# Penalty and group matrices on VectorE, GpSimd's work ordered behind yn, and the first layer's weights loaded first

### What does this kernel compute?

```python
# block 0, seven layers (adj with its diagonal set to 1)
q = x @ W_attn[l].T + b_attn[l]
s = (sigmoid(q @ x.T) + 1e-5 * eye) * adj
s = s / sum(s, axis=-1)
x = relu(relu((s @ x) @ W0[l].T + b0[l]) @ W1[l].T + b1[l]) + x0
...
return x @ Wf.T + bf
# block 1: e = leaky(src_i + dst_j); masked_e = where(adj > 0, e, -9e15)
# attention = softmax(masked_e); out = attention @ h
# block 2, five groups of the first 25 nodes
A = adj_g + eye; deg = sum(A, axis=-1); dinv = where(deg == 0, 0, deg ** -0.5)
norm_adj = dinv[:, :, None] * A * dinv[:, None, :]
out = relu(norm_adj @ (x @ W) + b)          # twice for each group, then a weighted sum
# block 3: h = layernorm(x) * gamma + beta; out = relu(adj @ h @ W_rel + b_rel + h @ W_root)
```

### What does the change do?

The penalty goes from GpSimd to VectorE, one batch at k = 12 ahead of y_norm, the other at k = 13 behind it. The group matrices are made on VectorE at k = 3 to 11 of the first pair, with masks of the full 50 x 50 blocks, and only the pow and one product stay on GpSimd; their transposes on TensorE move from k = 4, 6, 8, 10 to k = 11, 12, 13. GpSimd waits in each half for yn of the half, and its other work is ordered anew. Of the weights only layer 0 is loaded ahead of the second batch and of adjT.

```diff
-        start_loads = [(ident[:], t["ident"]), (bq[:], t["bq"]), (wqT[:], t["wqT"]),
-                       (w0T[:], t["w0T"])]
-        first_loads = [(w1T[:], t["w1T"]), (b0[:], t["b0"]), (b1[:], t["b1"]),
+        start_loads = [(ident[:], t["ident"]), (bq[:], t["bq"]), (wqT[:, 0], t["wqT"][:, 0]),
+                       (w0T[:, 0], t["w0T"][:, 0])]
+        first_loads = [(w1T[:, 0], t["w1T"][:, 0]), (b0[:], t["b0"]), (b1[:], t["b1"])]
+        layer_loads = [(wqT[:, 1:], t["wqT"][:, 1:]), (w0T[:, 1:], t["w0T"][:, 1:]),
+                       (w1T[:, 1:], t["w1T"][:, 1:]),
                        (wfT[:], t["wfT"]), (bf_rows[:], t["bf_rows"])]
...
+                    if n == LANES:
+                        pe.wait_ge(layers_loaded, layers_value)
...
-                    if p == 0 and k in (4, 6, 8, 10):
-                        norm_transposes((k - 4) // 2, "TR")
+                    if p == 0 and k in (11, 12, 13):
+                        norm_transposes(k - 11, "TR")
+                    if p == 0 and k == 13:
+                        norm_transposes(3, "ATT")
...
                 load_x(0)
-                load_x(1)
                 for to, src in start_loads[2:]:
                     sp.dma_start(to, src).then_inc(start_loaded, 16)
+                load_x(1)
                 for to, src in first_loads:
                     sp.dma_start(to, src).then_inc(first_loaded, 16)
                 load_adjT(1)
+                for to, src in layer_loads:
+                    sp.dma_start(to, src).then_inc(layers_loaded, 16)
...
                 def half(p, k):
-                    now, q = LANES * (p - 1), LANES * (p - 2)
-                    if p >= 1 and k in (1, 2):
-                        inverse_std(LN_ATT, now + k - 1)
+                    n = STEPS * p + k
+                    now, q, following = LANES * (p - 1), LANES * (p - 2), LANES * (p + 1)
+                    if n:
+                        pool.wait_ge(yn_ready, 2 * n)
+                    if p >= 1 and k < LANES:
+                        inverse_std(LN_ATT, now + k)
...
-                    if k == 13:
-                        for a in range(LANES):
-                            penalty(LANES * p + a)
+                        add_final_bias(following + 1)
+                    if p == 0 and k == 8:
+                        group_inverse()
...
+                def penalty(m):
+
+                    a = m % LANES
+                    dve.wait_ge(adjN_loaded[a], 16 * (m // LANES + 1))
+                    ts(adjN[a][:], adjN[a][:], 0.0, NEG_INF, ALU.is_le, ALU.mult)\
+                        .then_inc(pen_ready, 1)
...
+                def group_blocks(i):
+
+                    if i == 0:
+                        dve.wait_ge(consts_loaded, consts_value)
+                    for q in (2 * i, 2 * i + 1):
+                        tt(adj_blocks[:, G * q:G * q + G, :],
+                           adj25[:, q:q + 1, :].to_broadcast([R, G, R]),
+                           eye50[:].rearrange("p (g m) -> p g m", g=1).to_broadcast([R, G, R]),
+                           ALU.add).then_inc(self_ready, 1)
+                    for q in (2 * i, 2 * i + 1):
+                        blocks = adj_blocks[:, G * q:G * q + G, :]
+                        dve.wait_ge(self_ready, 4 * i + q % 2 + 1)
+                        tt(blocks, blocks, gmask[:], ALU.mult).then_inc(self_ready, 1)
...
+                    if k == 12:
+                        penalty(LANES * p)
...
-                    if p == 0 and k == 2:
+                    if k == 13:
+                        penalty(LANES * p + 1)
+                    if p == 0 and k in (3, 4, 5, 6):
+                        group_blocks(k - 3)
+                    if p == 0 and k in (7, 8):
+                        group_sums(k - 7)
+                    if p == 0 and k == 8:
                         group_degrees()
-                    if p == 0 and k in (4, 6, 8, 10):
-                        norm_columns((k - 4) // 2)
+                    if p == 0 and k in (10, 11):
+                        scale_rows(k - 10)
+                    if p == 0 and k in (11, 12, 13):
+                        norm_columns(k - 11)
+                    if p == 0 and k == 13:
+                        norm_columns(3)
```

More of the change, by code:

```diff
@@ L67, in build @@
         fw = sb("fw", [D, G])
-        gmask = sb("gmask", [R, G, GN])
-        eye25 = sb("eye25", [R, GN])
-        block_mask = sb("block_mask", [R, LANES, GN])
+        gmask = sb("gmask", [R, G, R])
+        eye50 = sb("eye50", [R, R])
         node_mask = sb("node_mask", [D, G, GN])
-        adj25 = sb("adj25", [R, PAIRS, GN])
+        adj25 = sb("adj25", [R, PAIRS, R])
         w_rel = sb("w_rel", [D, D])
@@ L136, in build @@
         fusedT = sb("fusedT", [D, R])
-        adj_self = adj3[0][0:R].rearrange("p c n -> p (c n)")[:, 0:GQ * GN]\
-            .rearrange("p (q g m) -> p q g m", q=PAIRS, g=G)
         adj_blocks = adj3[1][0:R].rearrange("p c n -> p (c n)")[:, 0:GQ * R]\
@@ L184, in y_out @@
             return Y[0:P, c // 2, (c % 2) * (D + 1):(c % 2 + 1) * (D + 1)]
-        start_loaded, first_loaded, consts_loaded = (sem("start_loaded"), sem("first_loaded"),
-                                                     sem("consts_loaded"))
+        start_loaded, first_loaded, layers_loaded, consts_loaded = (
+            sem("start_loaded"), sem("first_loaded"), sem("layers_loaded"), sem("consts_loaded"))
         x_loaded = [sem(f"x_loaded{a}") for a in range(LANES)]
@@ L218, in build @@
         self_ready, deg_step, deg_ready = sem("self_ready"), sem("deg_step"), sem("deg_ready")
-        dinv_ready, scaled_ready, blocks_ready = (sem("dinv_ready"), sem("scaled_ready"),
-                                                  sem("blocks_ready"))
+        dinv_ready, blocks_ready = sem("dinv_ready"), sem("blocks_ready")
         fuse_step, fmax_ready, fexp_ready = sem("fuse_step"), sem("fmax_ready"), sem("fexp_ready")
@@ L227, in build @@
         h1_ready, xh_ready, hn_ready = sem("h1_ready"), sem("xh_ready"), sem("hn_ready")
-        start_loads = [(ident[:], t["ident"]), (bq[:], t["bq"]), (wqT[:], t["wqT"]),
-                       (w0T[:], t["w0T"])]
-        first_loads = [(w1T[:], t["w1T"]), (b0[:], t["b0"]), (b1[:], t["b1"]),
+        start_loads = [(ident[:], t["ident"]), (bq[:], t["bq"]), (wqT[:, 0], t["wqT"][:, 0]),
[3 more added lines that the diff above has]
+                       (w1T[:, 1:], t["w1T"][:, 1:]),
                        (wfT[:], t["wfT"]), (bf_rows[:], t["bf_rows"])]
         const_loads = [
-            (adj25[:], t["adj25"]), (eye25[:], t["eye25"]), (gmask[:], t["gmask"]),
-            (block_mask[:], t["block_mask"]), (w_l1T[:], t["w_l1T"]),
+            (adj25[:], t["adj25"]), (eye50[:], t["eye50"]), (gmask[:], t["gmask"]),
+            (w_l1T[:], t["w_l1T"]),
             (w_aug[:, 0:D], t["w_l1"]), (a_rep[:], t["a_rep"]), (w1g[:], t["w1g"]),
@@ L248, in build @@
         first_value = 16 * len(first_loads)
+        layers_value = 16 * len(layer_loads)
         consts_value = 16 * len(const_loads)
@@ L431, in norm_transposes @@
                     to = fill(("normT", i), bank)
-                    pe.wait_ge(blocks_ready, 1)
+                    pe.wait_ge(blocks_ready, i // 2 + 1)
                     for j in range(2 * G):
@@ L794, in add_final_bias @@
                         .to_broadcast([P, C, D]), ALU.add).then_inc(bf_ready, 1)
[L796 to L801, removed]
                 def add_hidden(m):
@@ L818, in hidden_relu, with group_inverse @@
                         .then_inc(hid_ready, 1)
[L820 to L831, removed]
+                def group_inverse():
                     pool.wait_ge(deg_ready, 1)
@@ L837, in normalise_groups @@
                         .then_inc(dinv_ready, 1)
[L838 to L848, removed]
@@ L849, in normalise_groups @@
-                    ins.then_inc(blocks_ready, 1)
-                def half(p, k):
-                    now, q = LANES * (p - 1), LANES * (p - 2)
-                    if p >= 1 and k in (1, 2):
-                        inverse_std(LN_ATT, now + k - 1)
+                def half(p, k):
+                    n = STEPS * p + k
[4 more added lines that the diff above has]
+                        inverse_std(LN_ATT, now + k)
+                    if p >= 2 and k == 2:
+                        inverse_std(LN_OUT, q)
@@ L855, in half @@
                     if p >= 2 and k == 3:
-                        inverse_std(LN_OUT, q)
+                        add_hidden(q)
                     if p >= 2 and k == 4:
-                        add_hidden(q)
                         inverse_std(LN_HID, q)
-                    if p < LAST and k == 6:
-                        inverse_std(LN_IN, LANES * (p + 1))
-                    if p >= 2 and k == 7:
+                    if p < LAST and k == 5:
+                        inverse_std(LN_IN, following)
@@ L863, in half @@
+                    if p >= 2 and k == 6:
```

(60 more changed lines are left out.)

### What does the profiler show before the change?

How to read it: one execution, slowest core, us unless ns; L and a number is a source line. 1 busy time by engine, 2 the same in 40 slices (tenths; PEclk the granted TensorE clock), 3 DMA queues, 4 the chain that set the end, 5 groups by cost and what they waited for, 6 DMA issues and landing times.

```text
span 1600.4 us, 23404 instructions
## 1 busy us (share of the span) xinstructions
PE 1463.1 (91%) x8762; PEld 1079.6 (67%) x8762; DVE 1046.1 (65%) x2846; ACT 796.1 (50%) x1380; POOL 295.9 (18%) x290
## 2 busy tenths in 40 slices
PE   5899799988999799997999889997999979998775
PEld 3566467765677577775777667775777757775674
DVE  3465767666677667766677666766677676767552
ACT  2344246543666346653475535663456534655342
POOL 1710300122001310204111210113011041013111
PEclk9999899998999899998999999998999989999977
DMA  5300100021001110012000210011100110001100
GB/s 155 113 1 1 49 9 1 1 85 54 1 27 54 41 52 1 34 57 73 16 24 12 86 58 1 33 42 47 58 1 34 51 56 27 14 20 51 63 14 13
DMA packets 44406, 61.27 MB, mean 38 GB/s; under 512 B 2179, under 2 KB 43656, under 8 KB 44296
## 3 DMA queue, kind: packets, MB, share of 16 engines
q1 hardware_dynamic: 43503, 58.72, 10.7%
q10 hardware_dynamic: 793, 1.07, 0.2%
HBM read 55.48 MB, written 4.10 MB: 37 GB/s over the span
## 4 chain that ended last, share of the span: by engine, by line
PE 85%; DVE 8%; POOL 3%; SPq 2%; ACT 1%; issue 1%; DMA 0%; DVEq 0%
PE Y L348 23%; PE L L338 22%; PE M L365 7%; DVE yn L1200 6%; PE Z L327 6%; PE M L322 6%; PE L L425 3%; PE M L357 3%; PE L L506 3%; PE L L416 2%; PE L L460 1%; SPq L719 1%; PE L L451 1%; PE L L491 1%; PE L L380 1%; PE L L502 1%
## 5 line engine op out<-in xcount | busy, mean ns | idle before, releaser
L338 PE MATMUL L<-qT,xT 128*125 128x500 f32 x896 | 448.7, 602 | 0.0
L348 PE MATMUL Y<-zaug,S 125*125 125x129 f32 x3584 | 415.5, 273 | 0.0
L348 PEld LDWEIGHTS Y<-zaug,S 125*125 125x125 f32 x3584 | 405.7, 187 | 0.0
L1184 DVE TENSOR_TENSOR S<-S,adjT 125x500 f32<-125x500 f32 x448 | 306.6, 701 | 150.4 <-ACT S L933 143.2
L933 ACT ACTIVATE S<-L 125x500 f32<-125x500 f32 x448 | 254.1, 586 | 54.0 <-PE L L338 53.7
L1191 DVE SCALAR_TENSOR_TENSOR ysum<-zaug,Y 125x258 f32<-125x258 f32 x224 | 96.8, 432 | 224.5 <-PE Y L348 224.5
L338 PEld LDWEIGHTS L<-qT,xT 128*125 128x125 f32 x896 | 154.7, 194 | 104.9 <-issue 88.8
L940 ACT ACTIVATE tT<-M,b 128x500 f32<-128x500 f32 x112 | 75.8, 677 | 283.1 <-PE M L357 283.1
L1200 DVE TENSOR_SCALAR yn<-ysum,yrec 125x128 f32<-125x128 f32 x448 | 197.7, 561 | 7.9
L782 POOL TENSOR_TENSOR rstd<-var_eps,neg_half 125x4 f32<-125x4 f32 x64 | 65.2, 1019 | 616.3 <-DVE var_eps L1148 616.3
L357 PE MATMUL M<-ident,yn 125*128 125x125 f32 x448 | 90.8, 285 | 73.5 <-DVE yn L1200 73.3
(11 more groups left out here) (170 smaller groups left out, 1513.9 us busy)
## 6 DMA issues: line engine op xcount, KB each, us to landing
adjT<-in_adjT SPq DMA_DIRECT2D x17, 976.6 KB
adjN<-in_adj SPq DMA_DIRECT2D x16, 976.6 KB
adj<-in_adjT SPq DMA_DIRECT2D x14, 976.6 KB
X<-in_x SPq DMA_DIRECT2D x16, 250.0 KB
out_x<-X SPq DMA_DIRECT2D x14, 250.0 KB
adjT<-in_adjT ACTq DMA_DIRECT2D x1, 976.6 KB
w1g<-in_w1g SPq DMA_DIRECT2D x1, 640.0 KB
w2g<-in_w2g SPq DMA_DIRECT2D x1, 640.0 KB
```

The source lines that it names most:

```text
L338: mm(LOGIT[c], x_of(n)[:, chunk(c)], qT[:], start=True, stop=True)\
L348: ins = mm(y_out(ic), S[:, jc, chunk(ic)], zaug[a][:, jc, :], start=(jc == 0), stop=(jc == C - 1))
L1184: tt(S[:, c, :], S[:, c, :], adjT[m % LANES][m // LANES % 2][0:P, c, :], ALU.mult).then_inc(S_ready, 1)
```

### How long did it take before?

| | before |
|---|---|
| time, median of 3 | 1600.43 us |
| the profiled execution, its own time | 1602.17 us |
| its span | 1600.4 us |
| TensorE busy | 1463.1 us (91%) |
| VectorE busy | 1046.1 us (65%) |
| ScalarE busy | 796.1 us (50%) |
| GpSimd busy | 295.9 us (18%) |
| mean granted TensorE clock | 0.957 |
| yn, 448 operations | 197.7 us; 273 ns least, 286 ns median, 6968 ns most |
| pairs of yn in the chain of waits of 5.8 to 7.2 us each | 15, beginning at 170.77, 178.20, 352.18, 359.36, 535.61, 541.96, ... 1287.69, 1294.04, 1451.73 us |

### What did the forecast say?

The prediction took TensorE to bound the kernel, busy 1463.1 of 1600.4 us. Its terms summed as 1600 - 87 - 7 - 6 - 3 + 9 = 1506 us, with 1490 to 1524 us eight times in ten.

### Faster or slower?

Change in run time: -6.6%.

The changed kernel takes 1497.2 us, the median of 4 runs (1493.18 to 1498.99), against 1600.47 us before (1600.16 to 1602.38): a ratio of 0.9345, 95% interval 0.9325 to 0.9366 (the quotient of the two medians is 0.9355, inside that interval). About 103 us are gone. The kernel before, run seven times more beside the experiments, took 1603.13 us in the median (1597.67 to 1603.18 us, and once 1638.80 us in a slower state, a run that no ratio uses).

The account below looks back on a forecast made before the run.

Parts of the forecast that it names:

- The penalties' overlap: At the ends of pairs of batches, GpSimd's penalties hold up VectorE's yn while TensorE waits; 87 us removed.
- The group matrices: In the first pair TensorE waits for GpSimd's group matrices; about 7 us go, 3 us charged with a constants' wait.
- The loads: At the start, smaller weight loads let TensorE begin some 9 us earlier, until adjacency tiles bind; 6 us gained.
- GpSimd's other work off yn: GpSimd's work other than penalties and group matrices, kept off yn, gives perhaps 3 us.
- VectorE's penalties: Penalties added on VectorE, 1.5 to 2 us each, 16 times, about 28 us of work; 6 us charged.
- The reversed case of 1608 us: VectorE's penalties take 6.9 us each ahead of yn and masks, constants' wait in VectorE's order; about 1608 us, slower 0.02.

### Why was the prediction right, and where its terms were off?

The forecast was 1506 us with a range of 1490 to 1524; 1497.2 us were measured. It said that GpSimd's penalties hold up VectorE's yn at the end of each pair of batches while TensorE waits. That holds: with the penalty alone moved to VectorE the kernel took 1506.79 us, a ratio of 0.9403, against 0.9345 for the whole change, and the steps at the ends of the pairs became 96.4 us shorter. This is the main cause. (A step is the time between two starts of uT, an output that ScalarE writes once for each layer of each batch.) Term by term:

- The penalties' overlap, 87 us forecast: 96.4 us measured. The idle time was read well, 9.5 us at seven places; the loss behind it was mis-sized. I had put 2 us for the lower clock. With the penalty alone moved, TensorE's busy time in those steps fell by 25.1 us, about 3.1 us at each of eight places; the other 71.3 us were idle time. The first two pairs cost 14 us each in place of 11.5, with a longer second step.
- The group matrices, 7 us forecast: 10.3 us in the two steps where they stood. Their new place gave back 1.5 us in one step of the first pair and 0.7 in the next, where 3 us had been charged.
- The loads, 6 us forecast: none of it was seen in the time. With the order of loads alone the kernel took 1601.94 us in its one run, and its first uT came 0.3 us earlier than in the trace of the kernel before. Over six traces the first uT came at 36.7 to 39.7 us with the old order and at 36.4 to 36.8 us with the new one, so a gain of up to 3 us in some executions isn't excluded. The wrong step was to count an earlier first matmul as an earlier first step: the second batch's x, in TensorE's program order, held the logits (2.7 us of a lead of 8.8 us were left there), and those then ran at a granted clock of 0.61.
- GpSimd's other work off yn, 3 us forecast: none seen. In the steps without a penalty or group work the two traces agree to 0.02 us from the third step of pair 1 on. None of its 72 short pows of about 1 us overlapped a yn in the kernel before.
- VectorE's penalties, 28 us of work of which 6 us charged: 19.0 us of work, 1.18 us each, and no step longer for it. The estimate took four times a row of 500 columns at 491 ns; the 2000 columns went 1.7 times as fast as that, and why isn't shown here. VectorE was idle ahead of most of its sums and masks. The reversed case of 1608 us, which was given without a sum, supposed 6.9 us each.
- Behind the last layer the changed kernel took 1.2 us longer (98.0 against 96.8 us), which I hadn't counted. It is no sign of the change: this part took 92.4 to 99.5 us over six traces, 93.3 us with the changed kernel's penalties back on GpSimd, and the granted clock in it ranged from 0.82 to 0.74.

By these the sum is 96.4 + 10.3 - 2.2 - 1.2 = 103.3 us, where 94 were forecast. Part of the nearness is luck: 9 us of gains for loads and GpSimd's other work that weren't seen were nearly made up by 9.4 us more at the penalties, and the 6 us charged for VectorE's penalties weren't spent.

What the forecast didn't see at all is that no other engine was needed. With the penalty left on GpSimd in its old place but cut into four operations of 125x500, the kernel took 1505.01 us (ratio 0.9401), as fast as with VectorE's penalty. The changed kernel with its penalties back on GpSimd as whole operations, each begun right behind yn, one in each half, took 1506.28 us (0.9409). The fault of the kernel before was one undivided operation of 6.93 us beginning just ahead of a yn that TensorE was waiting for.

The Trainium skill, page "SBUF — State Buffer", section "Who interferes with whom", says that VectorE in a mode with two ports, which a tensor_scalar on SBUF can enter, and GpSimd exclude each other: whoever comes first has the pair of ports for the whole instruction. For yn against the penalty the trace agrees: two yn begun at 535.61 us lasted 5.79 us, to within 0.2 us of the penalty's end. That it is one instruction that is waited for and not the queue is what the kernel with the penalty cut in four shows: a pair of yn took 0.75 us there, ending 0.14 us behind the piece that was under way, with three more to come in that penalty. That it is the whole instruction isn't borne out by that kernel: 28 yn ran at their usual 0.29 us inside a piece that GpSimd had begun before them, where the rule would have had them wait for its end. For other operations too the traces show less than that rule, which is told below.

### What carries over to other kernels?

Where a VectorE operation on the critical path shows a median of 0.3 us and a longest of 7 us, look at what GpSimd has under way at that moment. Before moving that work to another engine, cut it into pieces or begin it right behind the critical operation. What a cut buys depends on where the critical operation falls beside a piece. Here the four pieces alone gave nine tenths of the whole change's gain (0.9401 against 0.9345). Whole operations begun right behind yn saved about 84 of the 96.4 us at the ends of the pairs, since they still held up masks. Either leaves VectorE's free time for something else. An earlier first matmul is worth nothing if the next item of that engine's program order still waits, and a pause costs more than its length: here 71.3 us of pauses brought 25.1 us of slower matmuls with them.

### What did the runs show of the hardware that was not expected?

A short GpSimd operation holds up VectorE only in parts of its span. With the penalty cut into operations of 125x500, 1.88 us each, yn that began between 0.02 us before and 0.28 us after the start of one ended 0.68 us after that start, 28 that began 0.46 to 1.11 us after it took their usual 0.29 us, and those that began 1.29 to 1.60 us after it ended at 1.96 to 2.04 us, just behind it. What GpSimd does in these parts isn't shown. The uncut operation of 6.93 us let none of the yn that met it through.

The pow of the group matrices on GpSimd doesn't exclude VectorE as the penalty does. The timeline of the kernel before, in the first pair:

```profile
48.69 9.49 POOL L833 TENSOR_TENSOR dinv<-deg,neg_half 50x40 f32<-50x40 f32 x1 [1.83 <-DVE deg L1332]
...
54.88 0.48 DVE L1200 TENSOR_SCALAR yn<-ysum,yrec 125x128 f32<-125x128 f32 x2
```

Two yn lie in the middle of a 9.49 us pow and take their usual 0.48 us, as do two more at 56.66 us. Length alone is thus no sign of danger; this pow has 40 columns only, the penalty 2000. Whether it is the columns or the kind of operation that counts wasn't tried.

Masks are held up for a part of a penalty only. In the last pair of the kernel before:

```profile
1459.55 6.93 POOL L800 TENSOR_SCALAR adjN<-adjN 125x2000 f32<-125x2000 f32 x1 [1.10 <-DMA adjN<-in_adj]
1460.55 4.57 DVE L1184 TENSOR_TENSOR S<-S,adjT 125x500 f32<-125x500 f32 x2 [1.83 <-ACT S L933]
...
1465.04 0.67 DVE L1206 TENSOR_TENSOR xT<-xT,uT 128x500 f32<-128x500 f32 x1
```

Two masks took 4.57 us, but the addition at 1465.04 us ran at its usual 0.67 us while the penalty went on to 1466.48 us by its span. The first of the two masks took 3.98 us of the 4.57 and ended 4.98 us after the penalty's start.

This is no chance of one place. In the changed kernel with its penalties back on GpSimd behind yn, nine masks began 1.6 to 3.1 us after the start of a penalty, and every one of them ended 4.98 to 5.00 us after it; of the masks beside a penalty that began 4.9 us or later after its start, none took more than 0.68 us. In the kernel before, every yn that met a penalty ended 7.0 to 7.1 us after the penalty's start, at the end of its 6.93 us. So a mask waits for about the first 4.3 us of the uncut penalty, and a yn that began up to 1.3 us after its start for all of it. The Trainium skill, "SBUF — State Buffer", section "Who interferes with whom", has a two-input operation of VectorE contend only for GpSimd's reads; the traces fit that if the penalty's reads end about 4.3 us after its start, which is an inference and wasn't tried by itself. By the whole-instruction rule the addition would have waited to 1466.48 us, and it didn't.
